# The first three rows in an order of their own, with a five-place weight ring, and the last row's second q product earlier

## The diff under test

The weight ring gets a fifth place, over `pa` as well. The low parts of the chunks are shared: chunk 0 and all odd ones from chunk 3 on go to POOL, the others to DVE. The straight-line code of the first rows is written anew on every engine: the modulation's first half is copied out ahead of row 1's statistics; h of rows 0 and 1 is split in two halves of four k each, with semaphores of their own, so that c_kv of those rows can begin on one half; c_kv of row 1 stands directly behind q of row 0, and the q and score products of rows 0 to 2 stand in an order without the slots' empty places. Scores 2 and 3 of row 0 go into the two Y banks. W_o's chunks are split in the same stretch. Row 1 takes its modulation from `mod_all` in place of a reload. In the slot of the last row, `q_product(B - 1, 0)` stands ahead of `out_product(B - 4, 0, 0)`, no longer behind it. The loops over the rows between are as before.

```diff
-RING = 4
+RING = 5
...
-        pa = sb("pa", [P, 2, PER_KV, P])
         with ExitStack() as early:
             ring = early.enter_context(nc.sbuf_tensor("ring", [P, RING, C], F32))
+        pa = sb("pa", [P, 2, PER_KV, P])
...
+        def s_bank(b, e):
+            return Y_BANK[e - 2] if not again(b) and e >= 2 else S_BANK[e]
...
-        POOLS = [c for c in CHUNKS if c[0] == "o" and c[1] % 2]
+        POOLS = [CHUNKS[0]] + CHUNKS[3::2]
...
+            def load_chunks(first, last):
+                for n in range(first, last + 1):
+                    load_chunk(n)
+
             load_x(0)
             sp.dma_start(cond[:, :, :], cond_t).then_inc(const_loaded, 16)
             sp.dma_start(bias[:, :], b_ada).then_inc(const_loaded, 16)
-            sp.dma_start(tables[:, :, :], rope).then_inc(const_loaded, 16)
-            for k in range(4):
-                load_ada(k)
-            for k in range(4, 7):
+            for k in range(5):
                 load_ada(k)
             spread_x(0)
+            load_ada(5)
             load_x(1)
+            load_ada(6)
             load_ada(7)
-            for n in range(RING):
-                load_chunk(n)
-            for n in range(RING, 8):
-                load_chunk(n)
+            sp.dma_start(tables[:, :, :], rope).then_inc(tables_loaded, 16)
+            load_chunks(0, 5)
             sp.wait_ge(mod_ready, 2)
             sp.dma_start(mod_dram, mod_all[:, :, :]).then_inc(mod_stored, 16)
+            load_chunk(6)
+            spread_x(1)
             load_x(2)
-            spread_x(1)
-            load_chunk(8)
-            load_chunk(9)
-            sp.wait_ge(mod_stored, 16)
-            load_mod(1)
+            load_chunks(7, 8)
             spread_ckv(0)
-            for n in range(10, 13):
-                load_chunk(n)
+            load_chunks(9, 11)
+            load_mod(2)
             spread_k(0)
-            load_chunk(13)
-            load_chunk(14)
+            load_chunks(12, 13)
+            load_x(3)
+            load_chunks(14, 15)
+            spread_x(2)
             spread_q(0, 0)
-            for n in range(15, 19):
-                load_chunk(n)
+            load_chunk(16)
+            spread_ckv(1)
+            load_chunk(17)
+            spread_q(0, 1)
+            load_chunk(18)
+            spread_k(1)
+            spread_p(0, 0)
+            spread_q(1, 0)
...
 
-            for i in range(3):
+            for i in range(1, 3):
...
+            def ckv_in_halves(b, first, second):
+                ends = (4 * first, 4 * second + 3)
+                for half, (signal, value) in ((first, (h_upper_ready, 1) if first else (h_lower_ready, 1)),
+                                              (second, (ht_ready, b + 1))):
+                    pe.wait_ge(signal, value)
+                    if half == first and again(b):
+                        pe.wait_ge(v_ready, b)
+                    mm = split_product(Cb[:, 0:LATENT], lambda s, k: ht[:, s, k, :], lambda m, k: wkd[:, m, k, :],
+                                       range(4 * half, 4 * half + 4), ends)
+                mm.then_inc(ckv_done, 1)
 
...
-                            if n == 0:
+                            if n == 0 and past(b, 1):
                                 pe.wait_ge(exp_done[2], b)
                     mm = split_product(Q_BANK[n][:, :], lambda s, k: ht[:, s, k, :],
-                                       lambda m, k: wq[:, m, k, n * N2:(n + 1) * N2], ks, KC)
+                                       lambda m, k: wq[:, m, k, n * N2:(n + 1) * N2], ks, (0, KC - 1))
                     if KC - 1 in ks:
                         mm.then_inc(q_done[n], 1)
+                    elif ks == [3] and n == 1:
+                        mm.then_inc(q_half_done, 1)
...
             for n in range(ADA):
                 adaln(n)
                 if n == KC + 2:
                     ada_transposes(0)
             ada_transposes(1)
-            pe.wait_ge(*split_done(("kd", KC - per)))
+            for k in range(0, KC, per):
+                pe.wait_ge(*split_done(("kd", k)))
             pe.wait_ge(mod_ready, 2)
-            ckv_product(0)
+            ckv_in_halves(0, 1, 0)
             for k in range(KC):
                 pe.wait_ge(*split_done(("q", k)))
                 q_product(0, 0, [k])
                 q_product(0, 1, [k])
-                if k == KC - 3:
+                if k == 3:
                     pe.wait_ge(*split_done(("kv", 0)))
                     kv_product(0)
+            ckv_in_halves(1, 0, 1)
+            q_product(1, 1)
+            scores(0, 0)
+            kv_product(1)
+            scores(0, 1)
+            q_product(1, 0)
+            ckv_product(2)
+            q_product(2, 1)
+            pv_product(0, 0, 0)
+            scores(1, 0)
+            kv_product(2)
+            scores(1, 1)
+            pv_product(0, 1, 0)
 
             def slot(i, parity):
+                if last(i - 1):
+                    q_product(i - 1, 0)
                 out_product(i - 3, 0, 0)
-                if past(i, 1):
+                if not last(i - 1):
                     q_product(i - 1, 0)
                 out_product(i - 3, 0, 1)
                 out_product(i - 3, 1, 0)
...
-            for i in range(1, 4):
-                slot(i, i % 2)
+            slot(3, 1)
             with pe.Fori(4, B, 2) as i:
                 slot(i, 0)
...
                     act.wait_ge(max_ready[e], b + 1)
                     if again(b):
                         act.wait_ge(pv_done[p], 2 * b)
-                    elif p == 1:
-                        act.wait_ge(*split_done(("o", KC - 2)))
-                        act.wait_ge(*split_done(("o", KC - 1)))
+                    else:
+                        act.wait_ge(*split_done(CHUNKS[3 * RING + p]))
                     for r in range(4):
                         n = 4 * e + r
                         ex = act.activation(probs[p][:, r % 2, 2 * (e % 2) + r // 2, :],
-                                            S_BANK[e][:, r * P:(r + 1) * P], ACT.Exp,
+                                            s_bank(b, e)[:, r * P:(r + 1) * P], ACT.Exp,
                                             bias=neg_max[:, n:n + 1], accum_out=sums[:, n:n + 1])
...
-                split_hi(CHUNKS[n])
+            def split_chunks_hi(first, last):
+                for n in range(first, last + 1):
+                    split_hi(CHUNKS[n])
+
+            split_chunks_hi(0, 1)
             modulate_lower(0)
-            for n in range(3, 9):
-                split_hi(CHUNKS[n])
+            act.wait_ge(h_lower, 1)
+            act.activation(ht[:, 0, 0:4, :].rearrange("p c (i b) -> p i c b", b=SQ), xt[:, :, 0:4, :], ACT.Copy
+                           ).then_inc(h_lower_hi, 1)
+            split_chunks_hi(2, 6)
             split_ckvt_hi(0)
-            for n in range(9, 11):
-                split_hi(CHUNKS[n])
+            modulate_lower(1)
+            split_chunks_hi(7, 11)
+            copy_v(0, 0)
+            split_chunks_hi(12, 13)
+            act.wait_ge(kt_zeroed, 1)
+            split_kt_hi(0)
+            split_chunks_hi(14, 15)
+            split_qt_hi(0, 0)
+            split_chunks_hi(16, 16)
+            modulate_lower(2)
+            split_ckvt_hi(1)
+            split_chunks_hi(17, 17)
+            split_qt_hi(0, 1)
+            split_chunks_hi(18, 18)
+            exps(0, 0)
+            exps(0, 1)
+            copy_v(1, 1)
+            exps(0, 2)
+            split_kt_hi(1)
+            exps(0, 3)
+            split_qt_hi(1, 0)
+            split_y_hi(0, 0)
...
-            row_stats(0)
-            halves_counted(0)
-            aggregate(0)
+            def prepare_x(b):
+                row_stats(b)
+                halves_counted(b)
+                aggregate(b)
+
+            def half_of_h(s, half):
+                ks = slice(4 * half, 4 * half + 4)
+                return ht[:, s, ks, :].rearrange("p c (i b) -> p i c b", b=SQ), xt[:, :, ks, :]
+
+            def split_chunk_lo(n):
+                split_lo(CHUNKS[n])
+
+            prepare_x(0)
             normalise(0)
             square_x(0)
-            row_stats(1)
-            halves_counted(1)
-            aggregate(1)
-            normalise(1)
-            dve.wait_ge(const_loaded, 48)
+            dve.wait_ge(const_loaded, 32)
             copy_ada(0)
             add_ada_bias(0)
+            prepare_x(1)
+            normalise(1)
+            square_x(1)
             copy_ada(1)
             add_ada_bias(1)
             dve.wait_ge(mod_ready, 2)
-            for n in range(2):
-                split_lo(CHUNKS[n])
             modulate_upper(0)
-            split_h_hi(0)
-            square_x(1)
-            for n in range(2, 8):
-                split_lo(CHUNKS[n])
+            high, whole = half_of_h(0, 1)
+            dve.wait_ge(h_upper, 1)
+            dve.tensor_copy(high, whole).then_inc(h_hi, 1)
+            dve.wait_ge(h_hi, 1)
```

(173 more changed lines are left out.)

41 lines of the change are left out of this document (14 added, 27 removed).

## The program it belongs to

```python
proj = cond @ W_ada.T + b_ada                       # one scale and shift per row
h = layernorm(x) * (1 + scale) + shift
q = h @ Wq.T                                        # 1024 -> 1024, 16 heads of 64
c_kv = h @ Wkd.T                                    # 1024 -> 256
k, v = c_kv @ Wku.T, c_kv @ Wvu.T                   # 256 -> 4 heads of 64 each
q, k = rope(q), rope(k)
attn = softmax(q @ k.T / 8)                         # 128 tokens; the mask hides nothing here
out = x + (attn @ v) @ Wo.T
```

## Where the time went without the edit

| what | before |
|---|---|
| time, median of 3 | 2130.77 us (2129.86 to 2131.65) |
| the profiled execution's own time | 2130.68 us, span 2128.9 us |
| PE busy | 2049.4 us, 96% of the span |
| DVE busy | 1357.0 us, 64% |
| POOL busy | 970.3 us, 46% |
| ACT busy | 839.6 us, 39% |
| granted TensorE clock, mean | 0.984 of full |
| chain that ended last, PE's share | 93% |

### One profiled run, no edit

One profiled execution on the slowest core, in us unless ns is written; L12 is line 12 of the kernel. 1 busy time (PEld: TensorE's weight loads), 2 busy tenths in 40 slices (PEclk: granted clock), 3 DMA queues, 4 the chain that ended last, 5 costly groups with the idle time before them and its releaser, 6 DMA issues.

```text
span 2128.9 us, 33858 instructions
## 1 busy us (share of the span) xinstructions
PE 2049.4 (96%) x10184; PEld 1636.3 (77%) x10184; DVE 1357.0 (64%) x2452; ACT 839.6 (39%) x2836; POOL 970.3 (46%) x780
## 2 busy tenths in 40 slices
PE   4489999999999999999999999999999999999997
PEld 2367888878878878888887887887888888788785
DVE  4556666666666666666666666666666666666653
ACT  1343344344334334334434433433433443443342
POOL 0345445444444543544544444454354454444442
PEclk8699999999999999999999999999999999999999
DMA  6435445445445445544544544544554454454443
GB/s 265 170 92 133 113 126 136 114 123 140 115 120 141 121 122 129 132 113 126 136 113 123 140 115 120 141 120 122 129 130 115 126 136 113 123 140 115 124 108 91
DMA packets 308467, 271.81 MB, mean 128 GB/s; under 512 B 108000, under 2 KB 271968, under 8 KB 307424
## 3 DMA queue, kind: packets, MB, share of 16 engines
q1 hardware_dynamic: 308448, 271.59, 48.1%
HBM read 86.38 MB, written 34.08 MB: 57 GB/s over the span
## 4 chain that ended last, share of the span: by engine, by line
PE 93%; DMA 2%; DVE 2%; POOL 1%; SPq 1%; issue 1%; ACT 0%; DVEq 0%; ACTq 0%; POOLq 0%
PE bank_g L367 17%; PE bank_h L367 16%; PE bank_a L367 16%; PE bank_b L367 16%; PE bank_c L367 13%; PE bank_h L440 3%; PE bank_g L440 3%; PE bank_a L426 2%; PE bank_e L426 2%; PE bank_d L426 2%; PE bank_f L426 2%; DMA xs<-in_x 1%; SPq L230 1%; DMA ring<-in_w_q 0%; POOL qt L907 0%
## 5 line engine op out<-in xcount | busy, mean ns | idle before, releaser
L919 POOL TENSOR_TENSOR q_nat<-q_nat,turned 128x512 f32<-128x512 f32 x128 | 206.8, 1616 | 655.4 <-DVE turned L697 655.4
L367 PE MATMUL bank_g<-wo,yt 128*128 128x512 f32 x1536 | 379.7, 396 | 0.0
L367 PE MATMUL bank_h<-wo,yt 128*128 128x512 f32 x1536 | 372.4, 391 | 0.0
L367 PEld LDWEIGHTS bank_g<-wo,yt 128*128 128x128 f32 x1536 | 283.3, 188 | 111.1 <-issue 52.5
L367 PE MATMUL bank_a<-wq,ht 128*128 128x512 f32 x1536 | 361.0, 390 | 5.2 <-DVE wq L806 3.5
L367 PE MATMUL bank_b<-wq,ht 128*128 128x512 f32 x1536 | 363.4, 392 | 0.0
L367 PEld LDWEIGHTS bank_a<-wq,ht 128*128 128x128 f32 x1536 | 288.8, 188 | 66.2 <-DVE wq L806 4.3
L367 PEld LDWEIGHTS bank_h<-wo,yt 128*128 128x128 f32 x1536 | 284.3, 188 | 59.4 <-issue 1.6
L367 PEld LDWEIGHTS bank_b<-wq,ht 128*128 128x128 f32 x1536 | 285.6, 189 | 57.1
L553 ACT ACTIVATE qt<-q_raw 128x512 fp32r<-128x512 f32 x128 | 144.6, 1130 | 441.6 <-DMA q_raw<-qsq 441.6
L367 PEld LDWEIGHTS bank_c<-wkd,ht 128*128 128x128 f32 x1536 | 193.6, 197 | 82.2 <-issue 57.6
(11 more groups left out here) (86 smaller groups left out, 2913.5 us busy)
## 6 DMA issues: line engine op xcount, KB each, us to landing
xs<-in_x SPq DMA_DIRECT2D x64, 512.0 KB, 3.9
xt<-xsq SPq DMA_DIRECT2D x256, 128.0 KB, 2.8
q_raw<-qsq SPq DMA_DIRECT2D x512, 64.0 KB, 2.1
pa<-psq SPq DMA_DIRECT2D x256, 128.0 KB, 2.6
pb<-psq SPq DMA_DIRECT2D x256, 128.0 KB, 2.7
res<-in_x SPq DMA_DIRECT2D x64, 512.0 KB, 3.7
out_y<-res SPq DMA_DIRECT2D x128, 256.0 KB, 2.8
ada_w<-in_w_ada SPq DMA_DIRECT2D x8, 1024.0 KB, 14.7
```

Source lines behind the costliest of these rows:

```text
L367: mm = pe.matmul(bank_ap, stationary(s, k), moving(m, k), start=(k == 0 and (s, m) == PASSES[0]), stop=(k == n_k - 1 and (s, m) == PASSES[ ...
L919: pool.tensor_tensor(q_nat[:, :], q_nat[:, :], turned[:, :], ALU.add).then_inc(q_added[n], 1)
```

## On the chip

Run time went down by 0.73%.

| | before | changed |
|---|---|---|
| time, median | 2130.43 us (2129.86 to 2131.65) | 2114.97 us (2113.77 to 2116.17) |
| ratio | 1 | 0.9927, 95% interval 0.9909 to 0.9944 |
| span of the profiled execution | 2128.9 us | 2114.4 us |
| row 0's first out product starts | 149.1 us | 132.6 us |
| from there to the end of the span | 1979.8 us | 1981.8 us |

The change makes the kernel 15.5 us faster where 40 us were forecast; 2114.97 us lies above the range of 2080 to 2106 us. The two stretches of the table add up to the difference of the spans: the front is 16.5 us shorter and the rest 2.0 us longer.

What follows compares the result with a forecast made beforehand. The prediction took only the kernel's two ends as movable, PE being busy between: 38 us off the front and 2 us off the end, -40 us in all, giving 2091 us, likely between 2080 and 2106.

Steps and rivals of the forecast that it cites:

- Bounded by its two ends, with PE full between: Whole kernel: PE busy in all 40 slices but the first two and the last, so only the ends move the time.
- Row 0's c_kv 13 us earlier, at 36 us: Front: with the modulation copy moved up and h in halves, row 0's c_kv starts about 36 us, before 49.1.
- Row 0's q done and row 1's c_kv begun near 60 us: Front: q follows the weight chunks and ends near 60 us; row 1's c_kv starts then, 32 us earlier.
- Row 0's scores near 72 us: Front: row 0's scores, at 106.8 us before after a wait of 8.6 us, come near 72 us.
- a late W_o chunk: Front, rival: one engine blocks another, slots start later than 150 us, about 2136 us; slower given 0.02.
- The first out product near 111 us: End of the front: 10 to 15 us of waits for turned q remain; out product starts 38 us earlier.
- 2 us gained at the end: Last row: moving the last q product up by an out half of 3.0 us gains about 2 us.

## Review

### Why the gain came out at 15.5 us and not at 40

**The main cause of the measured outcome.** The 15.5 us are a front that ends earlier, less a slightly longer end. Row 0's first out product, behind which PE is busy without a break until the last rows, starts at 132.6 us for 149.1. Two parts make these 16.5 us. With the copy of the modulation's first half moved up alone, the old kernel took 2123.7 us for 2129.9 beside it, and its out product started 6.2 us earlier. The other 10 us or so are the remaining rewriting of the first rows, which lets row 1's c_kv follow row 0's q; neither the fifth ring place, nor the order of SP's loads, nor the halves of h were taken one by one, so that this share is read from the traces and not shown by a run. That the gain was no larger has several causes. The out product came 21.6 us behind the forecast: 4 us were lost by the end of row 0's q, 11 us between it and row 0's scores, 7 us behind them; the end of the kernel lost 4 us more. The largest cause that a run shows is that SP's queue held a weight chunk: with the loads of chunks 12 and 13 put ahead of the DMAs that turn row 0's k, and nothing else changed, the kernel took 2108.1 us for 2115.0. Next comes, by the traces alone, the low clock of PE in the first rows, which the forecast left out.

**Bounded by its two ends, with PE full between: right.** PE's idle time lies in the first 133 and the last 65 us. (In the page before, PE is busy 4, 4 and 8 tenths in the first three slices, so not only the first two are short of full; nothing in the sum hangs on it.)

**Row 0's c_kv 13 us earlier, at 36 us: right in the main, 3 us too much.** It came at 38.9 us, 10.2 us earlier. It waited 6.05 us for DVE's split of W_kd's second chunk, which took 2.29 us beside POOL's work where 1.2 us is the time of such a split alone. The forecast had h as the last thing to come, and this split came after it.

**Row 0's q done and row 1's c_kv begun near 60 us: 4 us short.** Both came at 64.2 us; 3 of the 4 us were carried over from c_kv.

**Row 0's scores near 72 us: the first step that failed in kind.** They came at 86.8 us. The forecast left 12 us from the end of q to the scores and went straight to the turn of q; the trace has 22.6, of which PE waits 12.4. SP takes its DMAs in the order written, and had stood since 50.4 us at the small DMAs of row 0's k, with chunk 12's load behind them; ACT therefore split it at 69.4 us, and DVE, with that split ahead of the cast of row 1's h and the turn of row 0's q, idled 6.5 us. With the loads moved ahead, DVE's wait became 0.2 us, PE's wait within row 1's c_kv 0.6 us for 7.7, and q's end to the scores 15.4 us for 22.6, still above the forecast's 12, with 5.1 us of waits in them. The prediction did name a late W_o chunk as its rival, but as a path to a slower kernel. It was true in kind and cost 7 us of gain. The Trainium skill, "TensorE: Matmul & The Clock Gate", section "Architectural detail: the array is 16× 32×32, not 1× 128×128", has the queues of ACT and DVE as strict first in, first out; by that rule, the trace agrees: the cast whose inputs were ready at 64.2 us ran at 71.67 us, right behind the split.

**The first out product near 111 us: failed in size, by the clock.** It came at 132.6 us. From row 0's scores there the forecast had 39 us, with 10 to 15 us of waits for the turned q in them, and the trace has 45.8. The waits came to 12.7 us, inside the forecast, if for other things in part: 3.2 us for q's second half, 6.3 us for row 2's h and 3.2 us for row 2's c_kv. What the forecast left out, without a reason, is the granted clock, of which these are the rows, from q's end and from the scores (start and end, length, then busy us of PE, PEld, DVE, ACT and POOL, granted clock, DMA share, GB/s):

```profile
64.20:132.50 68.30, 43.23 (x189) 35.58 (x187) 41.51 (x64) 26.16 (x71) 34.33 (x26) 0.80 0.46 131
86.80:132.50 45.70, 33.03 (x140) 27.15 (x140) 28.18 (x50) 15.62 (x57) 22.27 (x19) 0.78 0.36 93
```

The products of the longer stretch, at the lengths they have in the full rows (two c_kv of 3.07 us, three q halves of 5.47, four score pairs of 1.43, two k/v of 1.40, two PV of 1.01), sum to 33.1 us. They were busy 43.2 us at a mean clock of 0.80, between the levels of 2.4 and 1.2 GHz: after its wait of 6.3 us row 2's c_kv took 5.43 us for 3.07, and after its wait of 3.2 us row 2's k/v product 2.93 us for 1.40. From the scores on, the same lengths sum to 24.6 us (one c_kv, two q halves, the rest as above) and PE was busy 33.0; 24.6 us and the waits of 12.7 make 37.3, so the 8.4 us of slower products are more than the 6.8 us by which this stretch missed. The kernel before had run its front in the same way, at 0.83 from row 1's c_kv to the out product, so the term could be read there. Some of these 8 to 10 us would only turn into waits at full clock; how much was not measured.

**2 us gained at the end: failed, on the wrong side in the trace.** The forecast shortened the chain from the last q product to the last scores by the out half that the product was moved past. But DVE turns the last row's other half of q only behind row 61's residual, which needs both halves of that out product, and POOL's low part of the moved half stands behind the adding of the other. Those two out halves and the q product take as long in one order as in the other, so by this chain nothing could be gained. The move exposed q to row 62's exponentials instead: PE idled 1.8 us, the granted clock fell from 1.00 to 0.77 in the next 7.3 us, and the product took 7.3 us for 5.5. Put back, the stretch from row 62's second scores to the last product took 55.3 us for 56.7. Up to the last row's second scores it was 28.6 us with the product put back, 28.5 us in the kernel before, and 28.8 us with the move in two profiled executions where the clock did not fall: the move gains nothing even then. The times of the two kernels, 2114.75 and 2114.97 us, can't be told apart; no gain of 2 us is there.

**The rival explanation, shared splits.** DVE and POOL do get in each other's way: a split of 1024 elements took DVE 1.2 us alone and 3.4 us beside POOL's, and POOL 2.35 us alone and 3.0 us each beside DVE's, four of them in 7.1 us. That is as long as one after the other: twice 1.2 and twice 2.35 make 7.1 us. Where POOL's split began first, at 53.4 us, it kept its 2.35 us, and DVE's, begun at 54.3 us, took 2.53 for 1.2. The Trainium skill, "SBUF — State Buffer", section "SBUF: two separate sides", says that the port pair of these two engines is an exclusive lock and not a split of bandwidth, also for a VectorE operation with two SBUF inputs against a GpSimd one that reads SBUF; the trace agrees with one after the other. Yet with chunks 0 to 10 all on DVE the kernel took 2114.8 us, the same: q ended at 63.7 us for 64.2, and DVE idled 6.2 us for chunk 12 there too.

**What stays open.** With the two chunk loads ahead on SP and chunk 18's split behind the first maxima the kernel took 2107.1 us, still 16 us above the forecast. Of that the traces show about 4 us in the end, 3 us in the first c_kv, and the low clock and the remaining waits, whose shares no run separates; ACT also idled 6.9 us for row 0's turned c_kv with later chunks' splits behind it, which was not tried. Moving chunk 18's split brought about 1 us in the times, within their spread, and 2.6 us at the out product's start in the trace, as DVE then stood at it a little later; a place behind all of row 0's maxima was not tried.

### What to carry to other kernels

When straight-line code interleaves loads, splits and small turning DMAs, look in each in-order queue for the stretch where it stands, and ask what ready work lies behind: here one swap of two lines on SP was worth 7 us, as much as moving the modulation's copy, while five splits moved from POOL to DVE were worth nothing. Before a product is moved up to shorten a latency chain, follow the chain of its consumer on every engine; if another product that was only swapped with it is also waited for, nothing is gained. And cost products in a stretch with waits by the rows at the low clock, not by the steady ones.

### What the runs showed of the hardware beyond what was expected

The same wait did not always cost the same. With q moved up PE idled 1.78 us ahead of it in five profiled kernels; in three (the changed kernel, the one with two chunk loads moved, and the one with both moves) the product then took 7.3 us, and in the other two, with the splits on DVE or chunk 18 alone moved, 5.7 us. In all five PE had been busy without a break ahead of the wait. The windows of the changed kernel and of the one with the splits on DVE (columns as above):

```profile
2053.20:2060.50 7.30, 7.26 (x25) 5.88 (x26) 1.25 (x3) 1.78 (x9) 0.00 (x0) 0.77 0.44 92
```

```profile
2055.20:2061.00 5.80, 5.72 (x25) 4.79 (x26) 1.25 (x3) 1.83 (x9) 0.00 (x0) 1.00 0.50 107
```

From row 62's second scores to the last row's it took 30.4 us in the three and 28.8 us in the two, against 28.5 us in the kernel before. So the same wait cost the path 0.3 us, or 1.9 us where the clock fell, and one profile of each kernel can't say which will be the rule.
